# A graph convolution kernel: GpSimd's gathers held by their own landed rows instead of by TensorE's tiles

### Which function is being tuned?

```python
def conv(h, W, b):
    m = jnp.concatenate([h[dst], h[src], edge_attr], axis=1) @ W + b
    return jax.ops.segment_sum(m, dst, num_segments=n_nodes)
h = jax.nn.relu(conv(x, W1, b1))
h = jax.nn.relu(conv(h, W2, b2))
x = _layernorm(x + conv(h, W3, b3))
```

### What does the change do?

GpSimd no longer waits for a TensorE tile before each second gather of a batch. It waits at three points: before gather 0 for all 16 gathers of the batch before, and before gathers 5 and 10 for the ones before them of the same batch. All 16 gathers of a batch count on one semaphore. The lists of sources and targets have four buffers instead of two, and ScalarE loads them one batch earlier. The wide product's tiles release nothing any more.

```diff
@@ -43,7 +43,8 @@
     BUILDS = DENSE // W
     BLOCK = (TILES + 1) * DENSE
     WORDS = TILES * DENSE // 2
-    PACE = 12
+    LISTED = 4
+    PAUSES = [0, 5, 10]
     QUARTERS = [0, 24, 50, 74, TILES]
     J = 8
     ROWS = [0, 112, L]
@@ -115,8 +116,8 @@
         group_start = sb("group_start", [1, GROUPS], i32)
         far_rows = sb("far_rows", [P, 2, FAR, J, PARTS * D], bf16)
         far_masks = sb("far_masks", [P, 2, FAR, J, GW], bf16)
-        far_src = sb("far_src", [P, 2, FAR, J], i32)
-        far_dst = sb("far_dst", [P, 2, FAR, J], i32)
+        far_src = sb("far_src", [P, LISTED, FAR, J], i32)
+        far_dst = sb("far_dst", [P, LISTED, FAR, J], i32)
         w_src = [sb(f"w_src{n}", [2 * D, D]) for n in range(LAYERS)]
         w_own = [sb(f"w_own{n}", [OWN, D]) for n in range(LAYERS)]
         acc_flat = sb("acc_sb", [P, B])
@@ -212,9 +213,9 @@
         keys_turned = sem("keys_turned")
         keys_kept = sem("keys_kept")
         w_loaded = sem("w_loaded")
-        far_src_loaded = [sem(f"far_src_loaded{k}") for k in range(2)]
-        far_dst_loaded = [sem(f"far_dst_loaded{k}") for k in range(2)]
-        far_landed = [[sem(f"far_landed{k}_{h}") for h in range(FAR)] for k in range(2)]
+        far_src_loaded = [sem(f"far_src_loaded{k}") for k in range(LISTED)]
+        far_dst_loaded = [sem(f"far_dst_loaded{k}") for k in range(LISTED)]
+        far_landed = [sem(f"far_landed{k}") for k in range(2)]
         parts_stored = [sem(f"parts_stored{n}") for n in range(LAYERS)]
         attr_landed = [sem(f"attr_landed{s}") for s in range(RING)]
         masked = sem("masked")
@@ -224,7 +225,6 @@
         attr_left = sem("attr_left")
         attr_summed = sem("attr_summed")
         far_summed = sem("far_summed")
-        paced = sem("paced")
         attr_kept = sem("attr_kept")
         attr_stored = [sem(f"attr_stored{k}") for k in range(2)]
         attr_loaded = [sem(f"attr_loaded{k}") for k in range(2)]
@@ -502,12 +502,12 @@
 
         def load_far(engine, g):
 
-            s = g % 2
-            if g >= 2:
-                for h in range(FAR):
-                    engine.wait_ge(far_landed[s][h], g // 2 * J * DMA)
-            if g >= BATCHES + 2:
-                engine.wait_ge(masked, far_group(g - 2, FAR - 1) + 1)
+            s = g % LISTED
+            before = g - LISTED
+            if before >= 0:
+                engine.wait_ge(far_landed[before % 2], (before // 2 + 1) * FAR * J * DMA)
+            if before >= BATCHES:
+                engine.wait_ge(masked, far_group(before, FAR - 1) + 1)
             for h in range(FAR):
                 start = start_of(engine, g % BATCHES * PER_BATCH + PER_BATCH - FAR + h)
                 engine.dma_start(far_src[:, s, h, :], src[bass.ds(start, GROUP)].rearrange("(p j) -> p j", j=J)
@@ -665,7 +665,7 @@
             def gather_rows(g, h, j):
                 layer = g // BATCHES
                 if h == 0 and j == 0:
-                    pool.wait_ge(far_src_loaded[g % 2], (g // 2 + 1) * FAR * DMA)
+                    pool.wait_ge(far_src_loaded[g % LISTED], (g // LISTED + 1) * FAR * DMA)
                     if g % BATCHES <= 1:
                         pool.wait_ge(parts_stored[layer], (2 * BATCHES if layer else 2) * DMA)
                 if j == 0 and g >= 2:
@@ -673,16 +673,15 @@
                     pool.wait_ge(far_summed, (g - 2) * FAR + h + 1)
                 nc.gpsimd.indirect_dma_start(
                     far_rows[:, g % 2, h, j, :], None, parts_d[layer],
-                    bass.IndirectOffsetOnAxis(ap=far_src[:, g % 2, h, j:j + 1], axis=0)).then_inc(far_landed[g % 2][h], DMA)
+                    bass.IndirectOffsetOnAxis(ap=far_src[:, g % LISTED, h, j:j + 1], axis=0)).then_inc(far_landed[g % 2], DMA)
 
             def gather_batch(g):
-                for h in range(FAR):
-                    for j in range(J):
-                        i = (h * J + j) // 2
-                        if g % BATCHES and j % 2 == 0:
-
-                            pool.wait_ge(paced, (g - 1 - BATCHES) * FAR * J // 2 + i + 1)
-                        gather_rows(g, h, j)
+                for i in range(FAR * J):
+                    if i in PAUSES:
+
+                        last, n = (g, i) if i else (g - 1, FAR * J)
+                        pool.wait_ge(far_landed[last % 2], (last // 2 * FAR * J + n) * DMA)
+                    gather_rows(g, i // J, i % J)
 
             def split_attr(n):
 
@@ -788,6 +787,7 @@
 
             load_attr(act, BATCHES + 1)
             load_far(act, BATCHES + 1)
+            load_far(act, BATCHES + 2)
             store_parts(act, BATCHES - 1)
             store_nodes(act, BATCHES - 1)
             for g in range(BATCHES, ALL):
@@ -795,8 +795,8 @@
                 act.wait_ge(far_summed, (g + 1) * FAR)
                 act.wait_ge(conv_ready, g)
                 nc.scalar.copy(acc_sb, acc_ps(g, slice(0, B))).then_inc(acc_kept, 1)
-                if g + 2 < ALL:
-                    load_far(act, g + 2)
+                if g + 3 < ALL:
+                    load_far(act, g + 3)
                 act.wait_ge(turned, g + 1)
                 nc.scalar.copy(own_sb[0:D, g % 2, :], turn_ps).then_inc(h_kept, 1)
                 if g + 2 < ALL:
@@ -925,12 +925,12 @@
 
             def make_far_masks(g):
 
-                dve.wait_ge(far_dst_loaded[g % 2], loads_of(g) * FAR * DMA)
+                dve.wait_ge(far_dst_loaded[g % LISTED], ((g - BATCHES) // LISTED + 1) * FAR * DMA)
                 for h in range(FAR):
                     dve.wait_ge(far_summed, (g - 2) * FAR + h + 1)
                     nc.vector.scalar_tensor_tensor(
                         out=far_masks[:, g % 2, h, :, :],
-                        in0=far_dst[:, g % 2, h, :].rearrange("p (j a) -> p j a", a=1).to_broadcast([P, J, GW]),
+                        in0=far_dst[:, g % LISTED, h, :].rearrange("p (j a) -> p j a", a=1).to_broadcast([P, J, GW]),
                         scalar=float((g % BATCHES * PER_BATCH + PER_BATCH - FAR + h) * GW - 1),
                         in1=from_one[:, 0:GW].rearrange("p (a n) -> p a n", a=1).to_broadcast([P, J, GW]),
                         op0=ALU.subtract, op1=ALU.is_equal).then_inc(masked, 1)
@@ -1084,10 +1084,8 @@
                     pe.wait_ge(parts_ready, g)
                 if layer and t in QUARTERS:
                     pe.wait_ge(block_loaded[g % 2][QUARTERS.index(t)], loads_of(g) * 2 * DMA)
-                wide = nc.tensor.matmul(acc_ps(g), parts[0:L, layer % 2, t, 0:2, :].rearrange("p k d -> p (k d)"),
-                                        blocks[0:L, g % 2, t, :], start=(t == 0), stop=False)
-                if layer and t % PACE == 0 and t // PACE < FAR * J // 2:
-                    wide.then_inc(paced, 1)
+                nc.tensor.matmul(acc_ps(g), parts[0:L, layer % 2, t, 0:2, :].rearrange("p k d -> p (k d)"),
+                                 blocks[0:L, g % 2, t, :], start=(t == 0), stop=False)
 
             def apply_narrow(g, tiles):
 
@@ -1116,7 +1114,7 @@
 
                 at = slice(DENSE + h * GW, DENSE + (h + 1) * GW)
                 pe.wait_ge(masked, far_group(g, h) + 1)
-                pe.wait_ge(far_landed[g % 2][h], (g // 2 + 1) * J * DMA)
+                pe.wait_ge(far_landed[g % 2], (g // 2 + 1) * FAR * J * DMA)
                 for j in range(J):
                     nc.tensor.matmul(acc_ps(g, at), far_rows[:, g % 2, h, j, 0:2 * D], far_masks[:, g % 2, h, j, :],
                                      start=(j == 0), stop=False)
```

### Where does the old version spend its time?

One profiled execution on the slowest core, in us unless ns is written; L12 is line 12 of the kernel. 1 busy time (PEld: TensorE's weight loads), 2 busy tenths in 40 slices (PEclk: granted clock), 3 DMA queues, 4 the chain that ended last, 5 costly groups with the idle time before them and its releaser, 6 DMA issues. The chain is left out here.

```text
span 3257.0 us, 62503 instructions
## 1 busy us (share of the span) xinstructions
PE 2845.8 (87%) x22952; PEld 1704.5 (52%) x22952; DVE 1460.4 (45%) x3427; ACT 1246.7 (38%) x2139; POOL 2063.7 (63%) x2568
## 2 busy tenths in 40 slices
PE   0049989999999999999839898999998999798998
PEld 0025555555555555555516565566665655454655
DVE  5478878888888888888201010111010111111111
ACT  1058888888888888888100000000000000000000
POOL 2726878888888888888536464555545544353543
PEclk9989999999999999999969999999999999899999
DMA  2135353535353535353759887898988989788883
GB/s 54 33 73 150 102 159 99 162 102 163 98 159 104 161 102 158 103 158 105 193 129 215 192 205 187 215 216 210 214 203 189 215 194 203 174 194 193 191 195 70
DMA packets 338275, 508.15 MB, mean 156 GB/s; under 512 B 253775, under 2 KB 289750, under 8 KB 309850
## 3 DMA queue, kind: packets, MB, share of 16 engines
q1 hardware_dynamic: 183583, 289.68, 35.8%
q10 hardware_dynamic: 111192, 151.49, 17.4%
q0 software_dynamic: 43200, 62.97, 9.5%
HBM read 352.40 MB, written 151.51 MB: 155 GB/s over the span
## 5 line engine op out<-in xcount | busy, mean ns | idle before, releaser
L674 POOL DMA_INDIRECT far_rows<-parts,far_src x1200 | 1276.6, 1064 | 849.5 <-issue 744.5
L1087 PE MATMUL ps<-blocks,parts 125*128 125x400 fp8e4 x7500 | 1664.3, 336 | 3.8 <-ACT blocks L773 2.1
L773 ACT ACTIVATE blocks<-ps 125x505 fp8e4<-125x505 f32 x2000 | 1163.2, 734 | 189.2 <-PE ps L1068 181.9
L1087 PEld LDWEIGHTS ps<-blocks,parts 125*128 125x128 bf16 x7500 | 748.1, 101 | 451.8 <-issue 23.2
L1068 PE MATMUL ps<-is_key,is_low 128*125 128x505 bf16 x2000 | 765.1, 389 | 67.1 <-DVE is_key L904 59.8
L1097 PE MATMUL ps<-blocks,parts 125*64 125x400 fp8e4 x7500 | 723.0, 336 | 0.0
L904 DVE TENSOR_SCALAR is_key<-from_one,parts 128x500 bf16<-128x500 f16 x2000 | 683.8, 391 | 30.4 <-PE ps L1068 26.4
L968 DVE COPY z<-ps 125x256 f32<-125x256 f32 x75 | 31.9, 425 | 1383.8 <-PE ps L1151 1383.8
L1097 PEld LDWEIGHTS ps<-blocks,parts 125*64 125x64 bf16 x7500 | 387.3, 110 | 321.1 <-issue 162.6
L1068 PEld LDWEIGHTS ps<-is_key,is_low 128*125 128x125 bf16 x2000 | 273.3, 138 | 324.1 <-DVE is_key L904 145.7
L797 ACT COPY acc_sb<-ps 128x500 f32<-128x500 f32 x50 | 28.8, 575 | 943.8 <-POOL node_rows L711 590.2
(11 more groups left out here) (100 smaller groups left out, 1360.2 us busy)
## 6 DMA issues: line engine op xcount, KB each, us to landing
blocks<-counts SPq DMA_DIRECT2D x100, 1137.5 KB
counts<-blocks ACTq DMA_DIRECT2D x25, 4375.0 KB
blocks<-counts SPq DMA_DIRECT2D x100, 1050.0 KB
far_rows<-parts,far_src POOLq DMA_INDIRECT x1200
attr_stage<-in_edge_attr SPq DMA_DIRECT2D x250, 64.0 KB
blocks<-counts SPq DMA_DIRECT2D x100, 132.0 KB
counts<-blocks ACTq DMA_DIRECT2D x25, 507.8 KB
blocks<-counts SPq DMA_DIRECT2D x100, 121.9 KB
```

Source lines behind the costliest of these rows:

```text
L674: nc.gpsimd.indirect_dma_start(far_rows[:, g % 2, h, j, :], None, parts_d[layer], bass.IndirectOffsetOnAxis(ap=far_src[:, g % 2, h, j:j + ...
L773: nc.scalar.activation(blocks[0:L, b % 2, :, n * W:(n + 1) * W], build[0:L, c % BUILD, 0:COLS].rearrange("p (t w) -> p t w", w=W), ACT.Cop ...
L1087: wide = nc.tensor.matmul(acc_ps(g), parts[0:L, layer % 2, t, 0:2, :].rearrange("p k d -> p (k d)"), blocks[0:L, g % 2, t, :], start=(t == ...
```

### How long did it take before?

| what | value |
|---|---|
| median of 3 runs | 3238.44 us (3233.88 to 3259.56) |
| the profiled execution, its own time | 3258.91 us |
| its span | 3257.0 us |
| TensorE (PE) busy | 2845.8 us, 87% |
| GpSimd (POOL) busy | 2063.7 us, 63% |
| VectorE (DVE) busy | 1460.4 us, 45% |
| ScalarE (ACT) busy | 1246.7 us, 38% |
| gathers L674 | 1200 instructions, 1276.6 us busy |
| dense product L1087, L1097 | 1664.3 us and 723.0 us busy |

### Did it help?

The kernel now needs 5.4% more time.

| | before | after |
|---|---|---|
| median of 10 runs | 3251.33 us (3226.93 to 3288.94) | 3419.23 us (3408.28 to 3457.03) |
| ratio after / before | | 1.054, 95% interval 1.0492 to 1.0587 |
| span of the profiled execution | 3257.0 us | 3414.5 us |
| TensorE busy | 2845.8 us | 2880.3 us |
| GpSimd busy | 2063.7 us | 2063.1 us |

The kernel became 5.4% slower. The predicted range ended at 3262 us. The ten runs of the kernel before include the three that were known ahead of the prediction.

The account below looks back on a forecast made before the run. TensorE was taken to bound layers 1 and 2 at 29.64 us a batch. Boundaries 10 us more and stalls 15 to 25 us less gave about 10 us less, from a fast median of 3238: 3227 us, range 3190 to 3262.

Parts of the forecast that it names:

- the size of a pause: GpSimd's wait for landed gathers: 3.8 us to land against 1.25 us between issues, so about 2.6 us a pause.
- the waits lie off the path: Layers 1 and 2: the removed GpSimd waits lie off TensorE's path; with the new ones a batch takes 25 us, under 29.64.
- The slack of one batch: Gathers are overwritten and read a batch apart, so when one is issued within the batch hardly matters.
- The strongest way to the other side: At DMA load 0.88 landing takes 7 us, gathers over 31 us a batch; node rows and sums late, some 3285 us.
- The boundaries: At the two layer boundaries TensorE waits for the gathers, so the pauses show: 2 x 2 x 2.6 = 10 us more.
- The gain that was forecast: ScalarE's DMA queue, last layer: two or three of about six stalls of 7 to 9 us go, 15 to 25 us less.

### Why was the prediction wrong?

**The cause.** The three waits for landed rows made GpSimd the engine that sets the rate. A batch of gathers in the last layer takes it 16 issues (15.1 us), 13 gaps of 0.30 us and three waits of 5.43 us on average, 35.3 us in all, while TensorE needs 29.64 us, the distance of two undisturbed batches before the change; the batches came 35.75 us apart. In the middle layer, where GpSimd also makes node rows, the same sum gives 32.3 us, and the batches took 32.15 us. With the three waits taken out and all else of the change kept, the kernel took 3245.5 us, 0.9965 times the kernel before (0.9921 to 1.0009), against 1.054 with them. With four waits in place of three the ratio was 1.0714.

**The step that failed was the size of a pause, and how many there are.** The prediction gave a batch 16 x 1.25 + 2 x 2.6 = 25 us, and concluded from it that the waits lie off the path. Both factors were wrong, the 2.6 us and the 2.

- A pause was put at 2.6 us from one landing, 3.8 us from issue to use less the 1.25 us between two issues, at the boundary of two layers. That landing was read at a moment when the DMA engines had little to do. The same trace has a landing under load a few microseconds earlier: the last of the first eight gathers of that batch was issued at 2460.87 us, and TensorE could sum them at 2468.41 us, 7.54 us later. Below are these two rows and the stretches of the two landings (columns: length, busy PE, PEld, DVE, ACT, POOL, clock, DMA share, GB/s):

```profile
2460.87 0.94 POOL L674 DMA_INDIRECT far_rows<-parts,far_src  x1 [0.30 <-issue]
2468.41 0.49 PE L1121 MATMUL ps<-far_masks,far_rows 128*128 128x50 bf16 x8 [5.56 <-DMA far_rows<-parts,far_src]
```

```profile
2460.90:2468.40 7.50, 1.95 (x24) 1.08 (x21) 0.00 (x0) 0.00 (x0) 5.67 (x7) 0.97 0.96 218
2470.80:2474.70 3.90, 0.01 (x1) 0.04 (x2) 0.00 (x0) 0.00 (x0) 2.93 (x4) 0.50 0.33 82
```

  The DMA share was 0.33 for the landing of 3.8 us, and 0.96 for that of 7.54 us. In the changed kernel a landing took 2.47 us at a share of 0.21 and 7.56 us at 0.98, and an average wait in the last layer 5.43 us, twice what was assumed. The Trainium skill says in "DMA: Bandwidth & Descriptors", section "Queues, rings and completion order", that each DMA engine takes turns between the queues it has work for, a packet at a time. By that rule a gather lands the later the more block packets stand beside it. The trace agrees in the direction, with 7.56 us against 2.47, but not in the order throughout: the longest landing of that stretch, 8.76 us, fell at a share of 0.75.
- Two pauses were counted for a batch, those before gathers 5 and 10; the wait ahead of a batch's first gather was counted as free. Alone it is: the kernel with only this wait took 0.9965 of the time before (0.9927 to 1.0003). But once GpSimd is late, it has just issued the gathers it waits for, and the wait can be the longest of the three (8.08 us in one place, where the next two took 1.78 and 5.55). The waits before gathers 5 and 10 alone gave 1.0231 (1.0156 to 1.0305), so the third, free by itself, added 3% to them. A cost that depends on what else is there can't be priced alone.

**The slack of one batch did not help.** The prediction said that a gather may be issued early or late in its batch. That holds while GpSimd is faster than TensorE. Slack of one batch is used up once; a rate that is too low by 6 us a batch costs 6 us in every batch after that. TensorE then also waited in front of its sums (10.08 us for landed rows in one batch), and its granted clock averaged 0.92 from 2620 to 3220 us, against 0.96 before.

**The strongest way to the other side was the right one, priced too low.** It said that landings of 7 us give a batch of over 31 us and a time of 3285 us. It had the mechanism, but again only two pauses (three of 5.75 us would have made 37 us), and its price was too low even so: 31.5 us a batch is 1.9 us over TensorE's 29.64, some 90 us over the 50 batches of two layers, and it added 47.

**The boundaries** were put at 10 us more in all. The starts of the sums' copies show 13.7 us more over the first two intervals of layer 1 (70.0 us before, 83.7 after) and 8.9 us more at the boundary of layers 1 and 2, 22.6 us together. Both come with the waits within a batch: with those before gathers 5 and 10 alone the two places took 82.8 and 50.3 us, with no waits 62.6 and 44.0 us. Layer 1's first copy also came 8.6 us later, but with no waits it came 5.1 us later too, and with the waits before gathers 5 and 10 alone 1.1 us earlier, so this part isn't shown to be the waits'.

**The gain that was forecast came, and bought nothing.** Two or three of six stalls in ScalarE's queue were expected to go. All long ones went: in the last layer 18 issues of the load of a batch's input rows (load_x) fell from 90.1 to 17.9 us. The reason given was wrong: with gathers that start earlier but no waits the same issues took 92.0 us, and with at most five in flight and no draining 86.5 us. That the stalls went was luck. And it could not help, since TensorE by then waited for GpSimd. In the kernel with the waits before gathers 5 and 10 alone the two can be seen to nearly cancel: no long issues, a GpSimd of some 30.6 us a batch, and 32.35 us a batch in the last layer, against 32.13 before.

**The parts that were not argued.** The lists of four batches do matter where GpSimd is late. With lists of two and the same three waits the ratio was 1.0851 (1.077 to 1.0932), and layer 1 took 37.84 us a batch instead of 32.15, since GpSimd's node rows, ScalarE's copy, the next list and GpSimd's next gather then form a loop. The kernel before had the same loop in layer 1 in a milder form, so the waits of GpSimd that the prediction put off the path were partly on it there. From 1820 to 2420 us TensorE was busy 577.25 us of 600 before, and all 600 without the three waits; layer 1 took 742.8 us from its first copy to its last before, and 725.1, 723.3 and 724.8 us in the three kernels that don't drain within a batch. Their medians are 11 to 14 us below that of the kernel before; the interval of each ratio (0.9965, 0.9965 and 0.9958) still reaches 1. Whether the lists or the missing releases bring this, no run separates. The one semaphore for both halves of a batch costs nothing that shows.

Not settled is why the stalls in ScalarE's queue vanish. They stayed with no waits, with the wait before gather 0 alone, and with at most five gathers in flight at all times (92.0, 87.7 and 86.5 us in 18 issues of load_x); they went in every kernel with drains in the middle of a batch (17.9 to 23.7 us). So a bound on the gathers in flight doesn't remove them. Whether the gaps without any gather free the queue, or TensorE's slower pace and with it fewer block loads at a time, no run tells apart.

### What carries over to other kernels?

A wait for one's own DMA to land, where the queue must run empty for it, costs the issuing engine a whole latency under load, each time (5.43 us on average here), and it counts against the engine's time a batch, not against the slack of the data: add up issues, gaps and waits and compare the sum with the period of the bounding engine. Take the latency from a stretch with the same DMA share as the one where the wait will stand. Where the number in flight has to be bounded, wait for the DMA a few places back instead of draining the queue: with five gathers in flight on five semaphores in turn the kernel stayed at 0.9958 of its time, where draining every five or six took it to 1.054. And look for what the bound of the new kernel hides: here a gain of some 18 us in one layer went under in a loss of 168 us, and only the kernels without the waits show it.

### What did the runs show of the hardware that was not expected?

- The landing of the last of five or six gathers of 128 rows of 384 bytes varied more than threefold within 50 us: 2.47 us at a DMA share of 0.21, 7.56 us at 0.98, and 8.76 us at 0.75. In layer 2 the wait behind four gathers averaged 4.57 us, behind five or six 5.43 us.
- A bound of five gathers in flight, each waiting 1.37 us on average where it waits, kept up with 29.64 us a batch under the block loads; the same gathers drained every five or six did not.
- The issue of one 125 KB load on ScalarE's queue took up to 17.82 us before the change and up to 24.63 us with at most five gathers in flight; with gathers drained in groups within the batch the longest of a kernel took 1.5 to 4.3 us.
